# A graph layer on one core: where the edges' inverse roots are computed, and when the first rows are gathered

### What is the reference?

```python
# x: 100000 x 256 float32; src, dst: 25000 edges, sorted by dst; 4 heads of 64
h = relu((x - mean(x)) / sqrt(var(x) + 1e-5))
q, k, v, skip = h @ Wq + bq, h @ Wk + bk, h @ Wv + bv, h @ Wskip + bskip
score = sum(q[src] * k[dst], per head) / 8
sa = softmax(score, over the edges of one dst)
rst = segment_sum(v[src] * sa, dst)
gate = sigmoid(concat([skip, rst, skip - rst]) @ Wg + bg)
rst = gate * skip + (1 - gate) * rst
rst = (rst - mean(rst)) / sqrt(var(rst) + 1e-5) * ln_scale + ln_bias
return x + where(rst > 0, rst, alpha * rst)
```

### Which lines change?

The edges' roots leave GpSimd. ScalarE computes a seed exp(-0.5 * ln(var + eps)), and VectorE makes one Newton step of it in three instructions, placed between others of its round. Before its queue ScalarE loads one table set that holds the logarithm and the exponential. GpSimd's gathers of a round are no longer split: all four source tiles, then all four target tiles. The first three groups' source rows are gathered one tile a block from the 22nd block before the last on, their target rows two tiles a block in six of the last eight.

```diff
-                    if k == BLOCKS - 1:
-                        edge_roots(-2, 0)
-                    if k == BLOCKS:
-                        edge_roots(-1, 1)
+                        for r in range(R):
+                            if k == BLOCKS - 22 + R * g + r:
+                                if r == 0:
+                                    gather_index(g, g)
+                                gather_src(g, g, r)
+                            if k == BLOCKS - 8 + 2 * g + r // 2:
+                                if r == 0:
+                                    gather_slot(g, g)
+                                gather_dst(g, g, r)
...
-                nc.gpsimd.tensor_tensor(erstd[:, b, lo:hi], emom[:, b, lo:hi, 1], eps4[:, lo:hi], ALU.add).then_inc(e_var_ready, 1)
-                pool.wait_ge(e_var_ready, i + 3)
-                nc.gpsimd.tensor_tensor(erstd[:, b, lo:hi], erstd[:, b, lo:hi], nhalf[:, lo:hi], ALU.pow).then_inc(e_rstd_ready, 1)
...
-            steady(pool, step, 0, BLOCKS + 4)
+            steady(pool, step, 0, BLOCKS + 4, MAIN - 2)
...
                 if e_live(i, 3):
-                    gather_first(i + 3, j + 3)
-                if e_live(i, 2) or e_live(i, -2):
-                    edge_roots(i, j)
-                if e_live(i, 3):
-                    gather_tiles(i + 3, j + 3, R // 2, R)
+                    gather_index(i + 3, j + 3)
+                    gather_slot(i + 3, j + 3)
+                    for r in range(R):
+                        gather_src(i + 3, j + 3, r)
+                    for r in range(R):
+                        gather_dst(i + 3, j + 3, r)
...
+            def edge_root(i, j, step):
+
+                b = j % 2
+                lo, hi = root_columns(i)
+                y = eseed[:, b, lo:hi]
+                if step == 0:
+                    dve.wait_ge(e_seed_ready, i + 3)
+                    nc.vector.scalar_tensor_tensor(out=ehalf[:, lo:hi], in0=y, scalar=-0.5, in1=y, op0=ALU.mult, op1=ALU.mult).then_inc(e_root_step, 1)
+                if step == 1:
+                    dve.wait_ge(e_root_step, 2 * (i + 2) + 1)
+                    nc.vector.scalar_tensor_tensor(out=ehalf[:, lo:hi], in0=emom[:, b, lo:hi, 1], scalar=EPS, in1=ehalf[:, lo:hi],
+                                                   op0=ALU.add, op1=ALU.mult).then_inc(e_root_step, 1)
+                if step == 2:
+                    dve.wait_ge(e_root_step, 2 * (i + 2) + 2)
+                    if e_live(i, 2) and e_past(i, 0):
+                        dve.wait_ge(e_xn_ready, 2 * (i + 1))
+                    if e_live(i, -2) and e_past(i, -4):
+                        dve.wait_ge(e_mixn_ready, i - 3)
+                    nc.vector.scalar_tensor_tensor(out=erstd[:, b, lo:hi], in0=ehalf[:, lo:hi], scalar=1.5, in1=y,
+                                                   op0=ALU.add, op1=ALU.mult).then_inc(e_rstd_ready, 1)
...
                 if gated:
                     edge_logit(i - 1, j - 1, 2)
+                if rooted:
+                    edge_root(i, j, 0)
                 if edges:
                     edge_prod(i, j, 1)
                 if gated:
                     edge_logit(i - 1, j - 1, 3)
+                if rooted:
+                    edge_root(i, j, 1)
                 if normed:
                     edge_positive(i - 3, j - 3)
                 if gated:
                     edge_logit(i - 1, j - 1, 4)
+                if rooted:
+                    edge_root(i, j, 2)
...
+            def edge_seed(i, j):
...
+                nc.scalar.activation(elog[:, lo:hi], emom[:, b, lo:hi, 1], ACT.Ln, bias=root_add[:, 0:1]).then_inc(e_log_ready, 1)
+                if e_past(i, 0):
+                    act.wait_ge(e_rstd_ready, i + 1)
+                act.wait_ge(e_log_ready, i + 3)
+                nc.scalar.activation(eseed[:, b, lo:hi], elog[:, lo:hi], ACT.Exp, scale=-0.5).then_inc(e_seed_ready, 1)
...
                 if e_live(i, 1):
                     edge_relu(i + 1, j + 1, 1)
+                if e_live(i, 2) or e_live(i, -2):
+                    edge_seed(i, j)
                 if e_live(i, -3):
                     edge_negative(i - 3, j - 3)
...
+            act.preload_act_table_set("natural_log_exp_and_others")
```

More of the change, by code:

```diff
@@ L112, in gnn_layer @@
         bias3 = sb("bias3", [3, BW], bf16)
-        nhalf = sb("nhalf", [P, 3 * R])
+        nhalf = sb("nhalf", [P, 2 * R])
         ones4 = sb("ones4", [P, R])
-        eps4 = sb("eps4", [P, 3 * R])
+        root_add = sb("root_add", [P, 1])
         xt = sb("xt", [P, XS, R * F])
@@ L141, in gnn_layer @@
         ebias = sb("ebias", [P, 2, 3 * R])
+        elog = sb("elog", [P, 3 * R])
+        eseed = sb("eseed", [P, 2, 3 * R])
+        ehalf = sb("ehalf", [P, 3 * R])
         kT = sb("kT", [P, C, R * P])
@@ L231, in gnn_layer @@
         e_mmv_ready = sem("e_mmv_ready")
-        e_var_ready = sem("e_var_ready")
+        e_log_ready = sem("e_log_ready")
+        e_seed_ready = sem("e_seed_ready")
+        e_root_step = sem("e_root_step")
         e_rstd_ready = sem("e_rstd_ready")
@@ L280, in gnn_layer, with steady @@
         loop_turn = [None]
-        def steady(engine, step, first, last):
+        def steady(engine, step, first, last, main=MAIN):
             for k in range(first, XS):
                 step(k, k)
-            with engine.Fori(1, MAIN) as i:
+            with engine.Fori(1, main) as i:
                 loop_turn[0] = i
@@ L289, in steady @@
                     step(i * XS + j, j)
-            for k in range(MAIN * XS, last):
+            for k in range(main * XS, last):
                 step(k, k % XS)
@@ L395, in _ @@
             nc.gpsimd.memset(ones4[:, :], 1.0).then_inc(ident_ready, 1)
-            nc.gpsimd.memset(eps4[:, :], EPS).then_inc(ident_ready, 1)
+            nc.gpsimd.memset(root_add[:, :], EPS).then_inc(ident_ready, 1)
             nc.gpsimd.memset(ident[:, :], 0.0).then_inc(ident_ready, 1)
@@ L436, in step, with gather_index @@
                     for g in range(3):
[L437 to L440, removed]
-                    if k == BLOCKS - 1:
-                        edge_roots(-2, 0)
-                    if k == BLOCKS:
-                        edge_roots(-1, 1)
-            def gather_first(g, j):
+                        for r in range(R):
[7 more added lines that the diff above has]
+                                gather_dst(g, g, r)
+            def gather_index(g, j):
                 if e_past(g, -EU):
@@ L457, in gather_first, with gather_slot @@
                     pool.wait_ge(e_xn_ready, 2 * (g - XR + 1))
+            def gather_slot(g, j):
                 if e_past(g, -XS):
@@ L464, in gather_first @@
                 nc.gpsimd.tensor_tensor(pool_mark[:, 0, j % EU:j % EU + 1], ones4[:, 0:1], ones4[:, 0:1], ALU.add)
[L465 to L491, removed]
-                nc.gpsimd.tensor_tensor(erstd[:, b, lo:hi], emom[:, b, lo:hi, 1], eps4[:, lo:hi], ALU.add).then_inc(e_var_ready, 1)
-                pool.wait_ge(e_var_ready, i + 3)
-                nc.gpsimd.tensor_tensor(erstd[:, b, lo:hi], erstd[:, b, lo:hi], nhalf[:, lo:hi], ALU.pow).then_inc(e_rstd_ready, 1)
+            def gather_src(g, j, r):
+                nc.gpsimd.indirect_dma_start(
+                    out=xsrc[:, j % XR, r * F:(r + 1) * F], out_offset=None, in_=x[:, :],
+                    in_offset=bass.IndirectOffsetOnAxis(ap=idx_b[:, j % EU, r:r + 1], axis=0),
+                    bounds_check=last_node, oob_is_err=True).then_inc(src_loaded[j % XR], 16)
@@ L496, in _, with gather_dst @@
+            def gather_dst(g, j, r):
+                nc.gpsimd.indirect_dma_start(
+                    out=xt[:, (j + FIRST_SLOT) % XS, r * F:(r + 1) * F], out_offset=None, in_=x[:, :],
+                    in_offset=bass.IndirectOffsetOnAxis(ap=idx_b[:, j % EU, R + r:R + r + 1], axis=0),
+                    bounds_check=last_node, oob_is_err=True).then_inc(dst_loaded[j % XS], 16)
             for k in range(3):
@@ L587, in edge_moments, with root_columns @@
                 last.then_inc(e_mv_ready, 1)
+            def root_columns(i):
+                return (0 if e_live(i, 2) else 2 * R), (3 * R if e_live(i, -2) else 2 * R)
+            def edge_root(i, j, step):
[17 more added lines that the diff above has]
+                                                   op0=ALU.add, op1=ALU.mult).then_inc(e_rstd_ready, 1)
             def edge_bias(i, j):
                 b = j % 2
-                lo = 0 if e_live(i, 2) else 2 * R
-                hi = 3 * R if e_live(i, -2) else 2 * R
+                lo, hi = root_columns(i)
                 dve.wait_ge(e_rstd_ready, i + 3)
@@ L634, in step @@
                         if k == BLOCKS + g:
+                            for n in range(3):
+                                edge_root(g - 2, g, n)
                             edge_bias(g - 2, g)
@@ L952, in e_step @@
                 mixed, normed, loaded_next = e_live(i, -2), e_live(i, -3), e_live(i, 2)
+                rooted = loaded_next or mixed
```

(16 more changed lines are left out.)

### What did one profiled run look like?

The page is one execution under the profiler, slowest core; times in us unless marked ns, Lnnn a source line. Parts: engine busy times, 40 slices in busy tenths (PEclk is TensorE's granted clock), DMA queues, the critical chain, the costliest instruction groups (busy, mean ns, idle before and its releaser), DMA issues. The chain is left out here.

```text
span 2418.7 us, 40834 instructions
## 1 busy us (share of the span) xinstructions
PE 2088.4 (86%) x9837; PEld 1446.5 (60%) x9837; DVE 2064.5 (85%) x6317; ACT 1786.9 (74%) x4676; POOL 1519.1 (63%) x1472
## 2 busy tenths in 40 slices
PE   2999999999999999999779888888888898988880
PEld 2666666666666666666556555555555555555550
DVE  6999999999999999999748778787777877778786
ACT  2999999999999999999645555555555555555561
POOL 1444444444444444444766888888888888888864
PEclk9999999999999999999889999999999999999995
DMA  3699999999999999999852222222222222222221
GB/s 131 158 273 258 279 270 263 274 266 269 274 266 268 274 272 264 275 262 277 222 140 77 85 92 95 83 93 85 89 88 90 93 85 87 86 93 94 83 71 36
DMA packets 124714, 413.60 MB, mean 171 GB/s; under 512 B 22312, under 2 KB 23894, under 8 KB 124610
## 3 DMA queue, kind: packets, MB, share of 16 engines
q0 software_dynamic: 57072, 177.94, 33.9%
q1 hardware_dynamic: 67538, 234.61, 26.6%
HBM read 260.26 MB, written 155.87 MB: 172 GB/s over the span
## 5 line engine op out<-in xcount | busy, mean ns | idle before, releaser
L1225 PE MATMUL y_ps<-wd_sb,hTe 128*128 128x257 f32 x3136 | 792.7, 395 | 0.0
L1225 PEld LDWEIGHTS y_ps<-wd_sb,hTe 128*128 128x128 f32 x3136 | 567.6, 191 | 150.8 <-issue 84.6
L413 POOL TENSOR_TENSOR rsqrt<-moments,guard 128x8 f32<-128x8 f32 (+1 forms) x200 | 38.6, 193 | 629.1 <-DVE moments L556 625.4
L1033 ACT ACTIVATE xn<-xt,xbias,rsqrt 128x256 f32<-128x256 f32 x784 | 404.6, 587 | 10.4 <-DVE xbias L565 9.4
L415 POOL TENSOR_TENSOR rsqrt<-rsqrt,nhalf 128x8 f32<-128x8 f32 (+1 forms) x200 | 327.3, 1637 | 15.6
L1064 ACT ACTIVATE prodT<-y_ps 128x256 f32<-128x256 f32 x784 | 286.7, 371 | 12.6 <-PE y_ps L1225 10.5
L470 POOL DMA_INDIRECT xsrc<-in_x,idx_b x200 | 251.3, 1257 | 48.0 <-issue 41.7
L576 DVE BATCH_NORM_STATS2 estats<-xsrc 128x6 f32<-128x256 f32 x200 | 80.4, 415 | 234.5 <-DMA xsrc<-in_x,idx_b 234.5
L551 DVE BATCH_NORM_STATS2 xstats<-xt 128x6 f32<-128x256 f32 x784 | 273.9, 411 | 7.2 <-DMA xt<-in_x 7.1
L1269 PE MATMUL qk_ps<-hTe,wq_sb 128*128 128x512 f32 x392 | 206.4, 652 | 79.7 <-DVE prodT L755 79.7
L607 DVE TENSOR_TENSOR wy<-y_ps,lns_bc 128x514 f32<-128x514 f32 x392 | 247.2, 672 | 7.0 <-ACT prodT L1064 6.9
(11 more groups left out here) (182 smaller groups left out, 4049.1 us busy)
## 6 DMA issues: line engine op xcount, KB each, us to landing
xt<-in_x SPq DMA_DIRECT2D x196, 512.0 KB, 6.5
ut<-in_x POOLq DMA_DIRECT2D x100, 512.0 KB, 7.2
out_rows<-ut SPq DMA_DIRECT2D x100, 512.0 KB, 5.3
vs<-in_x POOLq DMA_DIRECT2D x96, 512.0 KB, 6.9
out_rows<-vs SPq DMA_DIRECT2D x96, 512.0 KB, 4.8
states<-acc SPq DMA_DIRECT2D x49, 536.0 KB, 3.2
xsrc<-in_x,idx_b POOLq DMA_INDIRECT x200, 3.4
xt<-in_x,idx_b POOLq DMA_INDIRECT x200
```

The source lines that it names most:

```text
L1033: last = nc.scalar.activation(xn[:, b, r * F:(r + 1) * F], xt[:, j % XS, r * F:(r + 1) * F], ACT.Identity, bias=xbias[:, b, r:r + 1], scal ...
L1225: last = nc.tensor.matmul(y_ps[:, r, 0:F + 1], hT[:, b, (C * r + c) * P:(C * r + c + 1) * P], wd_sb[:, c, :], start=False, stop=(c == C - 1))
```

### What were the times without the change?

| what | value |
|---|---|
| time, median of 3 | 2420.57 us |
| time of the profiled execution / its span | 2420.38 us / 2418.7 us |
| busy over the span: TensorE, VectorE, ScalarE, GpSimd | 86%, 85%, 74%, 63% |
| edge stage, 1800 to 2100 us: TensorE, VectorE, ScalarE, GpSimd | 263.62, 233.71, 169.40, 254.39 us |
| granted TensorE clock in that window | 0.98 |
| waits, whole run: VectorE (source statistics) for the source gathers | 234.5 us, 47 times |
| waits, 1160 to 1250 us: VectorE (`ut`, line 623) for GpSimd's roots | 12.6 us, 4 times |
| waits, 1160 to 1250 us: TensorE (first edge transposes) for ScalarE's `xn` | 20.6 us, once |

### What was predicted before the run?

GpSimd's queue was taken to bound the edge round at 23.3 us, with TensorE taking over at 20.3 us; 2420.6 less 141 us (edge rounds) and 9 us (node stage's end) gave 2270 us, range 2245 to 2312 us.

### What happened to the run time?

Faster: a run takes 7.8% less time than it did.

The changed kernel takes 2232.19 us, the median of 4 runs (2230.95 to 2232.66), against 2420.81 us before: the ratio is 0.9217, with a 95% interval of 0.9201 to 0.9233, so it is 188.6 us faster.

What follows compares the result with a forecast made beforehand.

Steps and rivals of the forecast that it cites:

- GpSimd sets the round of 23.3 us: Edge stage: GpSimd runs without a pause, 23.3 us from scatter mark to scatter mark, so its queue sets the round.
- The roots take 4.3 us and slow the next transfer by 0.9 us: GpSimd's edge round: add and power hold it 4.3 us; the gather behind takes 1.96 us, its neighbours about 1.0.
- a little over 18 us: GpSimd's edge round: what stays of its queue once 4.3 us and most of 0.9 us are removed.
- TensorE takes over: Edge stage after the change: TensorE becomes the bound, its one lap without a stall having taken 19.4 us.
- Some of the waits between TensorE, ScalarE and VectorE will stay, so I put the round at 20.3 us: Edge stage: remaining waits between the three engines put the new round at 20.3 us, 3.0 us less than before.
- Some 47 steady rounds: Edge stage of 50 rounds: 3.0 us less over some 47 steady rounds, 141 us in all.
- 9 us at the end of the node stage: End of node stage: VectorE waited 12.6 us for roots queued behind gathers; spreading the gathers takes off 9 us.
- The way to a slower kernel, VectorE held by a late seed: Edge rounds: first Newton step waits for a seed behind the ReLUs; round 23.7 us, about 2440 us; slower 0.03.
- The rival that the order of the gathers made the gain: Edge stage: gathers behind roots awaiting VectorE's moments formed a ring of waits, broken by the new order; no chance given.

### Why was the prediction wrong?

The main cause of the gain is the one that the prediction named: GpSimd's queue was full and set the edge round, and the roots were the part of it that could go. With the first gathers spread and the gathers of a round in their old order, moving the roots alone takes the kernel from 2400.8 to 2235.0 us; putting an add and a power that nothing depends on back on GpSimd takes the changed kernel from 2232.2 to 2337.1 us. The prediction said 2270 us, with a range of 2245 to 2312 us, and the time is 2232 us. Point by point:

- **GpSimd sets the round of 23.3 us, though it is "85% busy": right.** Its busy time leaves out the 0.3 us between two transfers. No engine held it up, and in the changed kernel it waits for VectorE's rows about 0.6 us a round (18.4 us in 26 waits over 31 rounds, 1500 to 2100 us).
- **The roots take 4.3 us and slow the next transfer by 0.9 us: right for the kernel before; "a little over 18 us" stay: too low.** With a round of 19.4 us and 0.6 us of waiting, GpSimd's queue is about 18.8 us. That costs nothing, as it still fits under TensorE's lap, but with little to spare.
- **TensorE takes over: right.** It is busy for 300.00 of 300 us. Without the Newton step on VectorE the kernel takes 2230.5 us, the same time, so VectorE does not set the round. No run takes ScalarE's two instructions away; that they do not set the round either is read from TensorE's having no gap.
- **"Some of the waits between TensorE, ScalarE and VectorE will stay, so I put the round at 20.3 us": this is the step that failed.** The round is 19.42 us, TensorE's lap without a stall, to the hundredth. The 0.9 us of waits rested on no row. The waits seen on TensorE in the kernel before, 1500 to 2100 us, were mainly these, some 2.9 us a round:

```profile
PE qk_ps L1269 <- DVE prodT L755: 46.3, 26, 2.9
PE hT_ps L1257 <- ACT xn L1091: 29.4, 20, 1.5
```

They came from GpSimd's full queue: VectorE began each round about 5 us late, waiting for source rows (234.5 us in 47 waits), and so its products came late. In the same stretch of the changed kernel TensorE is busy for 600.00 of 600 us. With 18.4 us of work in a round of 19.4 us (283.55 of 300 us) VectorE kept ahead, and those waits went with their cause. The edge stage took 171.7 us less from its first transposes on, where the prediction's sum had 141.

- **"Some 47 steady rounds": also off.** The prediction took TensorE's lap without a stall for the only one in the trace. The kernel before had three of them in a row, from the key products at 1239.03 us over those at 1258.45 us to the two shown here, before TensorE was held up:

```profile
1277.88 1.88 PE L1269 MATMUL qk_ps<-hTe,wq_sb 128*128 128x512 f32 x4
...
1297.30 1.88 PE L1269 MATMUL qk_ps<-hTe,wq_sb 128*128 128x512 f32 x4
```

From scatter mark to scatter mark 43 rounds took 23.2 us or more; 43 rounds at 3.9 us are 168 of the 171.7 us.

- **9 us at the end of the node stage: mis-sized.** Gathering the first groups' rows over more blocks, and nothing else, takes off 17.7 us (2418.5 to 2400.8 us), and the first edge transposes come 17.7 us earlier. The sum took only part of one row, VectorE's 12.6 us of waits for the scale roots, and left out another: the same roots also held back the bias of VectorE's statistics in the last blocks. From 1160 to 1250 us the two rows are:

```profile
DVE ut L623 <- POOL rsqrt L415: 12.6, 4, 4.2
DVE xbias L565 <- POOL rsqrt L415: 5.9, 2, 3.0
```

Together they are 18.5 us, close to the 17.7 us gained. Four gathers of 1.3 us each ahead of the roots made blocks of 5.8 us last 8 to 10 us; with one or two gathers a block they stay at about 6.

The two shortfalls, 31 us in the edge stage and 9 us ahead of it, make up the miss of 38 us. The range was too narrow on its lower side for the same reason: it did not hold the case in which TensorE runs without a gap, although its lap was measured. With that lap the prediction's own sum would have given about 2228 us: 2420.6 less 3.9 us over 47 rounds, less the 9 us. That this comes so near to 2232 us is partly luck, as 183 us in the edge stage is 12 us too much and 9 us ahead of it is 9 us too little.

- **The way to a slower kernel, VectorE held by a late seed: did not come.** VectorE waits for the seed 6.2 us in 24 waits from 1500 to 2100 us, 0.26 us each, and the second key product behind it is early enough.
- **The rival that the order of the gathers made the gain: refuted as the main cause.** With the new order and the roots still on GpSimd the kernel takes 2371.3 us at a round of 22.96 us; with the old order and the roots off it, 2235.0 us. With the roots on GpSimd the order, and the place of the roots in it, moved 30 us; with the roots off it the order moved 3 us or nothing.

### What carries over to other kernels?

An engine is full when its queue never waits, whatever its busy share says: follow one round from mark to mark, gaps of issue included, and ask which instruction in it can go elsewhere. For the round that follows, take the next engine's lap without a stall, seen in the trace, as the likeliest value, when the other engines' queues are shorter than it; waits that are charged to the old bottleneck go with it, and a margin for them needs a row of its own. Work moved to an engine that stays below the new bound can be free: without the three VectorE instructions the changed kernel took 2230.5 us instead of 2232.2, and beside the two ScalarE instructions TensorE has no gap.

### What did the hardware show besides?

The price of a small GpSimd instruction depends on what VectorE does at that moment. In the kernel before, VectorE and GpSimd stood like this in the timeline:

```profile
1815.07 1.21 DVE L921 TENSOR_TENSOR pos<-pos,lns_bc 128x1024 f32<-128x1024 f32 x1
1815.35 1.00 POOL L492 TENSOR_TENSOR erstd<-emom,eps 128x12 f32<-128x12 f32 x1
```

The add on GpSimd starts inside VectorE's multiply and ends 0.07 us after it, having taken 1.00 us. The power behind it began at 1816.43 us and took 3.28 us. The first of the next two instructions of VectorE had begun just ahead of it; the second began inside it:

```profile
1816.37 1.17 DVE L932 TENSOR_TENSOR ut<-pos,lnb_bc 128x1024 f32<-128x1024 f32 x1
...
1818.30 1.21 DVE L938 SCALAR_TENSOR_TENSOR pos<-ut,xt 128x1024 f32<-128x1024 f32 x1
```

With the roots put back on GpSimd behind all gathers VectorE was idle at that moment, waiting for them; the same add took 0.23 us, and the power 2.31 us. An indirect transfer shows the same. With the roots behind the gathers, the issue of a scatter, otherwise 1.06 us, took twice as long beside a VectorE instruction with two operands in SBUF:

```profile
1811.41 1.06 POOL L530 DMA_INDIRECT out_rows<-ut,idx_b  x1 [0.18 <-issue]
...
1812.78 2.10 POOL L530 DMA_INDIRECT out_rows<-ut,idx_b  x1 [0.30 <-issue]
1812.79 1.21 DVE L900 TENSOR_TENSOR wy<-acc,coef 128x1024 f32<-128x1024 f32 x1
```

The Trainium skill, "SBUF — State Buffer", section "SBUF: two separate sides", says that VectorE and GpSimd share a pair of SBUF ports as an exclusive lock, taken for a whole instruction, and names a VectorE instruction with two SBUF inputs against a GpSimd one that reads SBUF as a case of it. The trace agrees for GpSimd as the one that waits: 1.00 against 0.23 us for the add, 2.10 against 1.06 us for the scatter. It does not agree for GpSimd's power holding the ports for its whole length: VectorE's instruction at 1818.30 us, which reads two operands in SBUF, began inside the power and took 1.21 us, the same as in all 43 rounds of this trace and as with the roots behind the gathers, where no power ran beside it.

So part of the roots' 4.28 us in the kernel before was waiting for VectorE; with VectorE idle they took 2.54 us. The add and the power that nothing depends on took 2.75 us, though VectorE was busy all the while. No long VectorE instruction was under way when that power started at 1815.03 us, and one that began in the middle of it did not hold it up:

```profile
1814.94 0.45 DVE L923 SCALAR_TENSOR_TENSOR wy<-vs,egt,wy 128x256 f32<-128x256 f32 x1
...
1816.48 1.24 DVE L821 TENSOR_TENSOR wv<-vs,aw 128x1056 f32<-128x1056 f32 x1
```

In these rows the add and the power are lengthened mainly by a VectorE instruction of over 1 us that is under way when they start, and not by one that begins later. The idle load is thus 1.53 us a round shorter than the roots had been, some 66 us over 43 rounds by an estimate, and that goes with its costing 105 us and not the 143 us or more that was expected of it. Which of GpSimd's instructions meet a long VectorE one changes with the order of the queue: with the roots at its end the roots and the mark ahead of the gathers became shorter, and the scatters longer (a mean of 1.60 us, against 1.09 before, 1500 to 2100 us). No run separates how much of the 30 us between the two orders this makes.
